# A recurrence of chained products, with and without filler products on TensorE

## What was changed

The five filler products and the one at the end of a step are left out. The semaphore `g1T_done`, which the last filler raised, is raised by the last product that writes `g1T_ps`. What is computed stays the same.

```diff
-FILL = 5
 HALVES_IN = INNER // P
...
                 nc.tensor.matmul(ag0_ps[:, 1], kT_v[:, c, P:2 * P], mem[:, W0:W0 + INNER], start=True, stop=True).then_inc(S["a1_done"], 1)
-                for _ in range(FILL):
-                    nc.tensor.matmul(g1T_ps[:, 0:CHUNK_TOKENS], w["ones"][:], kT_v[:, c], start=True, stop=True)
                 wait(pe, S["w1_new"], c)
...
                         mm = nc.tensor.matmul(g1T_ps[:, i * P:(i + 1) * P], h_rated[:, t, i * P:(i + 1) * P], dy[:, t],
                                               start=(t == 0), stop=(t == 1))
+                    return mm
...
-                first_transposed(1)
-                nc.tensor.matmul(dhaT_ps[1][:, 0:CHUNK_TOKENS], w["ones"][:], kT_v[:, c], start=True, stop=True).then_inc(S["g1T_done"], 1)
+                first_transposed(1).then_inc(S["g1T_done"], 1)
```

## The computation

```python
def mem_fwd(params, x):
    w0, w1, ln = params
    h = jax.nn.silu(x @ w0.T)
    y = h @ w1.T
    return x + rmsnorm(y, ln)

def step(carry, inp):
    mem, surp = carry
    k_c, v_c, th_c, eta_c, beta_c = inp
    def loss_fn(p):
        pred = mem_fwd(p, k_c)
        return jnp.mean((v_c - pred) ** 2 * th_c[:, :, None])
    grads = jax.grad(loss_fn)(mem)
    total = jnp.sqrt(sum((jnp.sum(g * g) for g in grads)))
    clip = jax.lax.stop_gradient(jnp.minimum(MAX_GRAD_NORM / (total + 1e-06), 1.0))
    new_surp = tuple((eta_c * s_ - g * clip for s_, g in zip(surp, grads)))
    new_mem = tuple((beta_c * m + ns for m, ns in zip(mem, new_surp)))
    return ((new_mem, new_surp), None)
```

## The kernel as it stood

| | us |
|---|---|
| median of three runs | 1693.97 |
| lowest, highest | 1693.43, 1706.19 |
| profiled execution, its own time | 1699.27 |
| its span | 1697.3 |
| TensorE matmul busy in the span | 1317.6 |
| VectorE busy | 956.8 |
| ScalarE busy | 705.8 |

### Its profile

How to read it: one execution, slowest core, us unless ns; L and a number is a source line. 1 busy time by engine, 2 the same in 40 slices (tenths; PEclk the granted TensorE clock), 3 DMA queues, 4 the chain that set the end, 5 groups by cost and what they waited for, 6 DMA issues and landing times. The chain is left out here.

```text
span 1697.3 us, 24366 instructions
## 1 busy us (share of the span) xinstructions
PE 1317.6 (78%) x7220; PEld 735.2 (43%) x7220; DVE 956.8 (56%) x2776; ACT 705.8 (42%) x1651; POOL 235.9 (14%) x198
## 2 busy tenths in 40 slices
PE   3762999999989999975569956578777765399997
PEld 1320233333333333334436645556566544256655
DVE  5433677677767777713434449666666533454553
ACT  1331366666656666650142215545544431321221
POOL 3331000000000000003220016411111173200000
PEclk9775599999989999995579978799999885599999
DMA  3115411221111221001000000000000000000000
GB/s 97 56 56 95 132 30 29 50 37 30 30 30 30 48 39 29 2 7 44 1 1 1 0 0 0 1 1 1 1 1 1 1 0 0 1 7 7 12 12 12
DMA packets 40446, 39.56 MB, mean 23 GB/s; under 512 B 8685, under 2 KB 37678, under 8 KB 39182
## 3 DMA queue, kind: packets, MB, share of 16 engines
q1 hardware_dynamic: 40334, 38.20, 10.3%
HBM read 29.46 MB, written 8.39 MB: 22 GB/s over the span
## 5 line engine op out<-in xcount | busy, mean ns | idle before, releaser
L486 DVE CUSTOM_DVE_ANT_0 attn_junk<-attn_ring,w_causal 128x896 bf16<-128x896 f32 (+7 forms) x512 | 374.8, 757 | 148.3 <-PE attn_ring L559 89.1
L469 ACT ACTIVATE attn_probs<-attn_score_ps 128x512 f32<-128x512 f32 (+3 forms) x768 | 345.5, 491 | 253.9 <-PE attn_score_ps L627 177.5
L559 PE MATMUL attn_ring<-attn_k_stack,attn_q_stack 72*128 72x512 bf16 (+3 forms) x768 | 221.1, 348 | 61.1 <-DMA attn_q_stack<-qk_parts 29.0
L623 PE MATMUL attn_score_ps<-attn_q_stack,attn_k_stack 74*128 74x512 bf16 (+3 forms) x768 | 230.7, 337 | 5.5 <-issue 3.8
L602 PE MATMUL attn_out_ps<-attn_probs,attn_V_slot 128*32 128x512 f32 (+3 forms) x1536 | 170.5, 517 | 7.1 <-ACT attn_probs L469 4.7
L1055 ACT ACTIVATE ffn_gated<-ffn_gate_ps 128x512 f32<-128x512 f32 x112 | 66.9, 597 | 236.0 <-PE ffn_gate_ps L1030 236.0
L559 PEld LDWEIGHTS attn_ring<-attn_k_stack,attn_q_stack 72*128 72x128 bf16 x768 | 61.6, 99 | 219.7 <-DVE attn_maxima L486 138.2
L1083 DVE TENSOR_TENSOR ffn_product<-ffn_up_ps,ffn_gated 128x512 f32<-128x512 f32 x96 | 66.3, 690 | 145.1 <-PE ffn_up_ps L1033 145.1
L1030 PE MATMUL ffn_gate_ps<-xT,w_ffn_gate 128*128 (+1 forms) x224 | 117.2, 604 | 12.1 <-PEq L80 12.1
L1033 PE MATMUL ffn_up_ps<-xT,w_ffn_up 128*128 (+1 forms) x224 | 116.1, 600 | 0.0
L623 PEld LDWEIGHTS attn_score_ps<-attn_q_stack,attn_k_stack 74*128 74x128 bf16 x768 | 74.7, 99 | 86.2 <-ACT attn_probs L469 40.6
(11 more groups left out here) (280 smaller groups left out, 1959.0 us busy)
## 6 DMA issues: line engine op xcount, KB each, us to landing
attn_k_stack<-qk_parts SPq DMA_DIRECT2D x48, 192.0 KB
qk_parts<-in_qk_parts_sb SPq DMA_DIRECT2D x16, 384.0 KB, 2.9
attn_q_stack<-qk_parts SPq DMA_DIRECT2D x64, 64.0 KB
attn_q_stack<-qk_parts SPq DMA_DIRECT2D x32, 96.0 KB
x<-in_x SPq DMA_DIRECT2D x8, 256.0 KB, 4.9
attn_q_stack<-qk_parts SPq DMA_DIRECT2D x64, 32.0 KB
out_x_in<-in_x SPq DMA_DIRECT2D x64, 32.0 KB, 2.0
out<-ffn_result SPq DMA_DIRECT2D x64, 32.0 KB, 1.8
```

The source lines that it names most:

```text
L469: nc.scalar.activation(probs[:, r % 2, g, lo:], score_ps[n % 3][:, lo:], ACT.Exp, scale=HEAD_DIM ** -0.5).then_inc(exp_done, 1)
L486: nc.vector.tensor_tensor_reduce(out=junk[:, G0(G) % 2, 0:width], in0=ring[G0(G) % 2][:, 0:width], in1=w["causal"][:, SEQ - width:SEQ], sc ...
L559: mm = nc.tensor.matmul(ring[p][:, c:c + width], q_stack[0:72, slot, i // TILES, g, i % TILES * P:(i % TILES + 1) * P], k_stack[0:72, slot ...
L623: mm = nc.tensor.matmul(score_ps[n % 3][:, lo:], k_stack[0:STACK, h, g, j * P:(j + 1) * P], q_stack[0:STACK, h, half, g, lo:], start=True, ...
```

## On the chip

Run time went up by 1.3%.

| | before | after |
|---|---|---|
| median of 19 runs each, us | 1697.49 | 1717.54 |
| ratio, 95% interval | | 1.0126 (1.0096 to 1.0156) |
| profiled execution: own time, span, us | 1699.27, 1697.3 | 1714.06, 1712.1 |
| first dy to sixteenth dy, us | 236.15 | 256.97 |

The kernel became slower by 1.3%, about 21 us. The recurrence alone accounts for it: from the first dy of step 1 to that of step 16 its trace grew by 20.82 us, 1.39 us a step in the mean of fifteen. The two spans differ by 14.8 us only, because in the profiled execution of after the stages in front, whose code is the same, ended 5.88 us earlier (first dy at 1096.40 against 1102.28).

What follows compares the result with a forecast made beforehand. The recurrence was taken as a serial chain of sixteen latency-bound steps, about 15.5 us each, no engine full. Clock loss of 2.0 to 2.8 us a step less 0.4, times sixteen, gave +26 to +38, taken as +28: 1722 us, range 1696 to 1758.

Steps and rivals of the forecast that it cites:

- The fillers carry the clock: In the wait for dy, the fillers take the 1.2 GHz stretch, so the dy chain behind them runs at 2.4 GHz.
- the fillers' own delay of the transpose: Between dy and its transpose, fillers hold the chain by at most 0.97 us; removing them wins 0.4 us a step.
- The product at the end of the step: At the step's end, it holds nothing, since w0 is renewed first and w1T's update comes after; no gain from removal.
- The clock was lost: Without fillers, transposes, both dh products, g1 and probably g0 start at 1.2 GHz: +2.0 to +2.8 us a step.
- g1 with g0: Eight gradient products in the dy chain, 0.21 us more each at the low clock, partly hidden: 0.7 to 1.5 us.
- the 1.3 us for the transposes and dh: Start of the dy chain at 1.2 GHz: two transposes cost 0.4 us more, two dh pairs 0.9, each step.
- The other side: The dy chain's products keep or restore the clock, winning only 0.4 us a step: 1687 us; chance of over 1% faster 0.06.

## Looking back

### Why the prediction was right, and which term was too large

**What set the outcome.** The kernel became about 21 us slower because TensorE now works a part of the chain that follows dy at 1.2 GHz instead of 2.4, in each of the sixteen steps. The chain is two transposes of dy, two pairs of products that multiply it back (dh), the gradients g1 and g0, and the norms that give clip. G1's 256-column products take 634 ns in the median; with the five fillers alone put back they take 379 in every step, and the kernel takes 1694.15 us, the time before the change (ratio 0.9993). With only the end-of-step product put back it takes 1719.3.

**The fillers carry the clock, as said, but they do not hold it up.** Before the change the clock was still low for a time in ten of the sixteen steps. The low stretch lay on y's products or on the fillers and was over before dh; in the other six steps the clock was not low. Without fillers it was low in g1 in all sixteen.

**The fillers held the chain a little, as said.** The prediction put the fillers' own delay of the transpose at 0.4 us a step in the mean, with 0.97 as the bound. The transpose now starts 0.14 us behind dy instead of 0.41, so 0.27 us was won there. The delay came from fillers at the low clock: in the nine steps in which they met it, it was 0.23 to 0.98 us, in the seven others 0.05 to 0.15. Another 0.10 us was won in the half step from clip to the next dy, a term that the prediction did not have. It is no delay by the fillers: y's products met the low clock in six of these fifteen half steps before the change and in two after it.

**The product at the end of the step held nothing, as said.** Its return alone changed neither the time (1719.3 against 1717.54 us) nor the stretch from the start of dy to the start of the operation that makes clip (9.01 us in both).

**The clock was lost, as said, but in most steps later in the chain.** The prediction had the chain start at 1.2 GHz and priced two transposes (0.4 us), both dh pairs (0.9) and g1 with g0 (0.7 to 1.5), 2.0 to 2.8 us in all; measured were 1.75 (dy to clip grew from 7.53 to 9.01 us although the transpose came 0.27 sooner). The term that was too large is the 1.3 us for the transposes and dh: from the start of the first transpose to that of g1 the chain grew by 0.45 us in the mean of the sixteen steps. In thirteen of them the transposes and the first dh pair ran at 2.4 GHz as before (0.70 us for the pair), and the clock fell 1.9 to 3.0 us after dy's start; in the first, fifth and thirteenth alone the chain started at 1.2 GHz (1.22 us for the pair), as the prediction had it for all. It took the clock to fall ahead of the wait and to stay low through it, which happened in the fifth and the thirteenth step. From g1's start to g0's the chain grew by 0.83 us and from g0's to that of the next product, the gain's, by 0.49: 1.32 together, within the range given for them. 0.45 + 1.32 is 1.77, and 0.02 was won behind. With 0.45 in place of 1.3, the prediction's sum would have been 1.15 to 1.95 a step.

**The sum.** 1.75 - 0.27 - 0.10 = 1.38 us a step, 22 us over sixteen steps; the ratio of 1.0126 gives 21 us. The forecast was +28. The sum behind it, +26 to +38, was too high as a whole; the stated range of 1696 to 1758 us, wider than that sum on both sides, held the measured 1717.54.

**The other side.** The way to a faster kernel was that the chain's own products keep the clock or restore it at once, so that only the fillers' delay is won. They did neither: in the step whose dy starts at 1216.89 us the clock fell at about 1219.3 and was back at about 1222.7, when g1 was done and g0 under way. With three fillers instead of five the chain ran at 2.4 GHz from dh on in three of sixteen steps, which took 7.21 to 7.40 us from dy to clip where the other thirteen took 8.72 to 8.93, and the kernel took 1711.06 us. In those three steps too the low stretch had come earlier, on y's products or the fillers.

**Not the idleness itself.** After 2.85 us without work the transpose started 0.15 us behind dy, and the first dh pair took its 0.70 us. A late start of an idle engine is no part of the loss.

The Trainium skill, "TensorE: Matmul & The Clock Gate", section "HAM oscillation — how this bites in real kernels", describes a kernel whose short bursts of products wait for DMA in between: the clock is lowered in each wait, and every burst starts slow. This trace, where the waits are for VectorE and ScalarE, agrees in that a low stretch comes back in every step. It differs in where that lies: in thirteen of sixteen steps the granted clock still read 1.00 through the wait, the burst began at full speed, and the clock fell behind its first products. For this kernel the measurement decides.

### What to carry to other kernels

In a chain of small products with waits between them, a product that nobody reads can still be worth its time: look at the granted clock of the work behind the wait, not only at what the filler delays. The clock may fall all the same; what counts is on which products. Price both sides from timelines, the delay as the time from the operand's end to the product's start (0.27 us a step here), the clock as the same stretch at both levels (7.28 against 8.93 us from dy to clip in two steps of one trace, 1.65 us). Place and amount count: four calls of the same kind in a neighbouring gap bought nothing, and three in place of five left the chain at 2.4 GHz in three steps of sixteen.

### What was not expected of the hardware

- In thirteen of sixteen steps the clock did not fall in the idle time but after work had begun again: 1.00 from 1215 to 1219 in the step shown, 0.50 from 1220 to 1222, 1.00 again at 1223. In these steps the wait was paid for by work that stands well behind it, and the first products behind it ran at full speed.
- Filling one gap of the step (1.89 us of products where TensorE waits for `hT`) did not keep the clock for the chain behind the next gap: 0.50 in g1's time, and dy to clip 8.99 us against 9.01 with no fillers at all.
- The clock fell in steps whose gaps were shorter, too: before the change TensorE never stood idle for more than 1.89 us at a time between the first and the last chain, and it fell in nine of the fifteen steps behind the first.
- With three fillers the steps were nearly two-valued, about 7.3 or 8.9 us from dy to clip, with only two steps a little off (7.40 and 8.72). The low stretch lay ahead of dh in the short steps and inside the chain in the long ones. What decides when it comes was not settled.
